# A four-layer block: router layer and second norm as one pipeline over tiles, with attention's first four weight pieces made beside it

**Profiler page.** One profiled execution on the slowest core, in us unless ns is written; L12 is line 12 of the kernel. 1 busy time (PEld: TensorE's weight loads), 2 busy tenths in 40 slices (PEclk: granted clock), 3 DMA queues, 4 the chain that ended last, 5 costly groups with the idle time before them and its releaser, 6 DMA issues. The chain is left out here.

```text
span 3099.1 us, 52266 instructions
## 1 busy us (share of the span) xinstructions
PE 2935.0 (95%) x16968; PEld 2252.1 (73%) x16968; DVE 1857.1 (60%) x3164; ACT 1785.8 (58%) x3121; POOL 994.8 (32%) x956
## 2 busy tenths in 40 slices
PE   3499999999999999999999996799999999999997
PEld 3377777777777777777777765588888888888875
DVE  4266767767667666667667663355555555555555
ACT  1277677777777776777777761344444444344443
POOL 0235344444445354353444352220211102011003
PEclk9699999999999999999999996899999999999998
DMA  1301001111111110111010000110101101011000
GB/s 64 95 31 50 30 24 46 31 31 37 38 32 43 31 42 26 31 53 31 29 39 31 29 2 25 55 43 20 47 20 34 41 20 41 20 41 34 20 28 31
DMA packets 57819, 109.57 MB, mean 35 GB/s; under 512 B 24705, under 2 KB 30209, under 8 KB 57601
## 3 DMA queue, kind: packets, MB, share of 16 engines
q1 hardware_dynamic: 57600, 106.78, 10.9%
HBM read 100.92 MB, written 5.83 MB: 34 GB/s over the span
## 5 line engine op out<-in xcount | busy, mean ns | idle before, releaser
L729 DVE SCALAR_TENSOR_TENSOR hs<-pj,cw,hs 128x511 f32<-128x511 f32 (+2 forms) x384 | 287.4, 748 | 157.1 <-ACT hs L659 147.9
L1322 ACT ACTIVATE probs<-a_s,nmax 128x128 f32<-128x128 f32 (+3 forms) x256 | 135.2, 528 | 382.0 <-DVE nmax L1359 381.3
L822 POOL TENSOR_TENSOR yb<-hst,cf 128x512 f32<-128x512 f32 x128 | 138.9, 1086 | 585.2 <-ACT hst L692 578.8
L73 PE MATMUL pj<-xh,whs_h 128*128 128x512 f32 x512 | 228.9, 447 | 51.2 <-POOL whs_l L815 41.4
L765 DVE TENSOR_TENSOR M<-M,cbm 128x512 f32<-128x512 f32 x256 | 240.4, 980 | 6.2 <-ACT M L701 4.5
L73 PE MATMUL ob<-wo_h,gh 128*128 128x512 f32 x512 | 232.9, 455 | 3.5 <-issue 2.0
L697 ACT ACTIVATE M<-lb 128x512 f32<-128x512 f32 x256 | 152.6, 596 | 118.7 <-PE lb L594 118.1
L755 DVE TENSOR_TENSOR xdt<-tb,cf 128x512 f32<-128x512 f32 x128 | 88.5, 692 | 214.2 <-issue 174.4
L75 PE MATMUL pj<-xh,whs_l 128*128 128x512 f32 x512 | 205.1, 401 | 0.0
L74 PE MATMUL pj<-xl,whs_h 128*128 128x512 f32 x512 | 203.7, 398 | 0.0
L837 POOL TENSOR_TENSOR yb<-yb,sgate 128x512 f32<-128x512 f32 x128 | 177.6, 1388 | 78.1 <-DVE yb L775 65.4
(11 more groups left out here) (286 smaller groups left out, 8353.6 us busy)
## 6 DMA issues: line engine op xcount, KB each, us to landing
raw<-in_scan_pieces SPq DMA_DIRECT2D x96, 512.0 KB, 3.3
araw<-in_attention_pieces SPq DMA_DIRECT2D x64, 512.0 KB, 3.3
nrow<-scratch_n_row SPq DMA_DIRECT2D x384, 2.0 KB
raw<-in_bc_pieces SPq DMA_DIRECT2D x16, 256.0 KB, 2.6
scratch_coef<-coef SPq DMA_DIRECT2D x1, 2112.0 KB, 9.6
cf<-scratch_coef SPq DMA_DIRECT2D x16, 132.0 KB, 2.2
x_raw<-in_xT SPq DMA_DIRECT2D x1, 2048.0 KB, 7.8
acc<-in_x SPq DMA_DIRECT2D x1, 2048.0 KB, 14.0
```

What stands on the lines that cost most here:

```text
L73: pe.matmul(out, sh, mh, start=first and i == 0, stop=False)
L729: dve.scalar_tensor_tensor(out[:, shift:], bank[:, 0:SEQ - shift], w[:, 3 - shift:4 - shift], out[:, shift:], ALU.mult, ALU.add).then_inc( ...
L822: pool.tensor_tensor(yb[i % 4][:, :, :], hst[i % 2][:, :, :], coef(half, SKIP, 0), ALU.mult).then_inc(skip_ready, 1)
L1322: act.activation(probs[i % NZ][:, :], sb_[i % 2][:, 0:width], ACT.Exp, bias=nmax[:, i:i + 1], accum_out=rsum[:, i:i + 1]).then_inc(s_read[ ...
```

**Starting point.**

| What | Value |
|---|---|
| time, median of 3 | 3101.55 us (3100.39 to 3102.17) |
| the profiled execution | 3100.85 us, its span 3099.1 us |
| TensorE busy | 2935.0 us, 95% of the span |
| VectorE, ScalarE, GpSimd busy | 1857.1, 1785.8, 994.8 us |
| mean granted TensorE clock | 0.973 of full speed |
| slices 25 and 26 of 40 (77.5 us each) | TensorE busy 6 and 7 tenths, clock 0.6 and 0.8 |

**Reference program.**

```python
x = layernorm(x + scan_layer(x))                 # first layer, 60% of the time
# router layer, x is [1024, 512]
base_out = x @ W_base.T + b_base
logits   = x @ W_router.T + b_router             # 8 experts
weights  = sparsemax(logits)                     # sort, cumsum, support, tau, max(z - tau, 0)
h        = einsum('bsd,edr->bser', x, lora_A)    # rank 16
x = layernorm(x + base_out + einsum('bser,bse,ero->bso', h, weights, lora_B))
# attention: 32 heads of 128, causal, sequences of 512; weights come in pieces of 512 KB
x = layernorm(x + softmax(mask(q @ k.T * scale)) @ v @ wo)
x = layernorm(x + x @ W.T + bias + low_rank_update(x))
```

**Patch.**

`router_layer` is now called inside `attention`, behind attention's buffers and helpers. Both norms around it use `TileNorm`: VectorE makes the statistics, GpSimd the scale and shift (four small operations), ScalarE applies them. Every engine has a written-out order over tiles: turn and low-rank product of tiles 0 to 3, then turn, base product of tile t - 4 and low-rank product for tiles 4 to 7, then experts, base products 4 to 7 and the turns of the second norm. The base products have four PSUM banks instead of two. The sparsemax is done in two halves of four tiles. The low halves of the router's weights are made on GpSimd instead of VectorE, and the small weights are loaded before the large ones. Attention's first four weight pieces are loaded and split within this block (ScalarE and GpSimd). The buffer for the last layer's W takes the place of `vals` instead of `wq`, so that its load is issued after the last `mix` instead of the last `q`.

```diff
@@ router_layer: class Norm goes, TileNorm (until now used by the last layer alone) is used in its place @@
+        nb, hb, ob = ([S.ps(f"r_{name}{i}") for i in range(n)] for name, n in (("n", 2), ("h", 2), ("o", 4)))
+        before, last = TileNorm(S, "norm1"), TileNorm(S, "norm2")
...
+            sp.dma_start(rawa[:, :, 0:NR], D["loraA"].rearrange("(k p) o -> p k o", p=P)).then_inc(a_full, 16)
+            sp.dma_start(rawa[:, :, NR:], D["routerT"].rearrange("(k p) o -> p k o", p=P)).then_inc(a_full, 16)
+            sp.dma_start(router_b[:, :], row_on_all(D["router_b"])).then_inc(b_full, 16)
             sp.dma_start(raw[:, :, :], D["baseT"].rearrange("(k p) o -> p k o", p=P)).then_inc(w_full, 16)
-            sp.dma_start(rawa[:, :, 0:NR], D["loraA"].rearrange("(k p) o -> p k o", p=P)).then_inc(w_full, 16)
-            sp.dma_start(rawa[:, :, NR:], D["routerT"].rearrange("(k p) o -> p k o", p=P)).then_inc(w_full, 16)
+            sp.dma_start(base_b[:, :], row_on_all(D["base_b"])).then_inc(b_full, 16)
             sp.dma_start(lora_b[:, :], D["loraB"]).then_inc(b_full, 16)
-            sp.dma_start(base_b[:, :], row_on_all(D["base_b"])).then_inc(b_full, 16)
-            sp.dma_start(router_b[:, :], row_on_all(D["router_b"])).then_inc(b_full, 16)
+            for n in range(PRELOADED):
+                load_piece(sp, 0, n)
...
+            def scale(n, first, end):
+                before.pool_scale(pool, consts, n, first, end)
+            def w_low(k):
+                pool.wait_ge(w_hi, 1 + k + 1)
+                pool.tensor_tensor(w["l"][:, k, :], raw[:, k, :], w["h"][:, k, :].bitcast(F), ALU.subtract).then_inc(w_lo, 1)
+            def bias(t):
+                if t == 0:
+                    pool.wait_ge(b_full, 48)
+                pool.wait_ge(turned, t + 1)
+                pool.tensor_tensor(tile(t), tile(t), base_b[:, :], ALU.add).then_inc(biased, 1)
+            def scale_last(t):
+                last.pool_scale(pool, consts, t, t, t + 1)
+            for n, value in enumerate((LN_EPS, -0.5, -1.0)):
+                pool.memset(consts[:, n:n + 1], value).then_inc(made, 1)
             for k in range(NE):
-                pool.memset(kcol[:, :, k:k + 1], float(k + 1)).then_inc(kmade, 1)
-            norm.pool(pool)
-            pool.wait_ge(b_full, 48)
-            for t in range(NT):
-                pool.wait_ge(norm.turned, t + 1)
-                pool.tensor_tensor(K.acc[:, t, :], K.acc[:, t, :], base_b[:, :], ALU.add).then_inc(biased, 1)
+                pool.memset(kcol[:, :, k:k + 1], float(k + 1)).then_inc(made, 1)
+            pool.wait_ge(made, 3 + NE)
+            scale(0, 0, 1)
+            scale(1, 1, 2)
+            pool.wait_ge(w_hi, 1)
+            pool.tensor_tensor(wa["l"][:, :, :], rawa[:, :, :], wa["h"][:, :, :].bitcast(F), ALU.subtract).then_inc(w_lo, 1)
+            scale(2, 2, 4)
+            scale(3, 4, 6)
+            scale(4, 6, 8)
+            for k in range(KD):
+                w_low(k)
+            for n in (0, 1):
+                low_piece(pool, 0, n)
+            for t in range(4):
+                bias(t)
+            low_piece(pool, 0, 2)
+            bias(4)
+            low_piece(pool, 0, 3)
+            bias(5)
+            scale_last(0)
+            bias(6)
+            scale_last(1)
+            bias(7)
+            for t in range(2, NT):
+                scale_last(t)
...
+            def turn(t):
+                pe.wait_ge(before.x_ready, t + 1)
+                if t >= 2:
+                    pe.wait_ge(x_lo, t - 1)
+                for k in range(KD):
+                    done = pe.transpose(nb[t % 2][:, k * P:(k + 1) * P], K.acc[:, t, k * P:(k + 1) * P], K.ident[:, :])
+                done.then_inc(turned, 1)
...
+            def turn_last(t):
+                pe.wait_ge(last.x_ready, t + 1)
+                pe.wait_ge(x_lo, NT + t - 1)
...
+            def low_rank(t):
+                pe.wait_ge(w_lo, 1)
+                pe.wait_ge(x_lo, t + 1)
+                if t >= 2:
+                    pe.wait_ge(h_read, t - 1)
+                split3(pe, hb[t % 2][:, 0:NH], [(x(t, k), (wa["h"][:, k, :], wa["l"][:, k, :])) for k in range(KD)]).then_inc(h_ready, 1)
+            def base(t):
+                if t >= 4:
+                    pe.wait_ge(added, t - 3)
+                for k in range(KD):
+                    if t == 0:
+                        pe.wait_ge(w_lo, 1 + k + 1)
+                    split3(pe, ob[t % 4][:, :], [(x(t, k), (w["h"][:, k, :], w["l"][:, k, :]))], first=k == 0, last=False)
+            def h_turn(t):
+                pe.wait_ge(h_scaled, t // HT + 1)
+                if t < 2:
+                    pe.wait_ge(h_read, NT)
+                else:
+                    pe.wait_ge(ht_read, t - 1)
+                pe.transpose(hb[t % 2][:, 0:P], h_of(t), K.ident[:, :]).then_inc(ht_ready, 1)
+            def experts(t):
+                if t == 0:
+                    pe.wait_ge(b_full, 48)
+                pe.wait_ge(ht_read, t + 1)
+                pe.matmul(ob[t % 4][:, :], hT[t % 2][:, :], lora_b[:, :], start=False, stop=True).then_inc(o_ready, 1)
+            for t in range(4):
+                turn(t)
+                low_rank(t)
+            for t in range(4, NT):
+                turn(t)
+                base(t - 4)
+                low_rank(t)
+            h_turn(0)
+            h_turn(1)
+            experts(0)
+            experts(1)
+            base(4)
+            h_turn(2)
+            experts(2)
+            base(5)
+            h_turn(3)
+            h_turn(4)
+            experts(3)
+            base(6)
+            turn_last(0)
+            h_turn(5)
+            experts(4)
+            base(7)
+            turn_last(1)
+            h_turn(6)
+            experts(5)
+            turn_last(2)
+            h_turn(7)
+            experts(6)
+            turn_last(3)
+            experts(7)
+            for t in range(4, NT):
+                turn_last(t)
...
+            apply(0)
+            act.wait_ge(a_full, 32)
+            act.activation(wa["h"][:, :, :], rawa[:, :, :], ACT.Copy).then_inc(w_hi, 1)
+            apply(1)
+            x_high(0)
+            apply(2)
+            apply(3)
+            x_high(1)
+            h_copy(0)
+            x_high(2)
+            h_copy(1)
+            apply(4)
+            x_high(3)
+            apply(5)
+            h_copy(2)
+            for k in range(KD):
+                w_high(k)
+            x_high(4)
+            apply(6)
+            apply(7)
+            h_copy(3)
+            for t in range(5, NT):
+                x_high(t)
+                h_copy(t - 1)
+            h_copy(NT - 1)
+            for n in (0, 1):
+                high_piece(act, 0, n)
+            ht_copy(0)
+            ht_copy(1)
+            high_piece(act, 0, 2)
+            ht_copy(2)
+            high_piece(act, 0, 3)
+            ht_copy(3)
+            apply_last(0)
+            ht_copy(4)
+            apply_last(1)
+            x_high(NT)
+            ht_copy(5)
+            apply_last(2)
+            x_high(NT + 1)
+            ht_copy(6)
+            apply_last(3)
+            x_high(NT + 2)
+            ht_copy(7)
+            for t in range(3, NT):
+                if t + 1 < NT:
+                    apply_last(t + 1)
+                x_high(NT + t)
...
+            def sparsemax(half):
+                tiles = slice(half * HT, (half + 1) * HT)
+                zz, src = z[:, tiles, :], zs[:, tiles, :]
+                sorted_z = src
...
+            def scale_h(half):
+                dve.wait_ge(h_read, (half + 1) * HT)
+                hh = h[:, half * HT * NE:(half + 1) * HT * NE, :]
+                dve.tensor_tensor(hh, hh, wt[:, :, :].rearrange("p t e -> p (t e)").unsqueeze(2).broadcast_to([P, HT * NE, RANK]),
+                                  ALU.mult).then_inc(h_scaled, 1)
+                dve.wait_ge(h_scaled, half + 1)
...
+                last.vector_stats(dve, tile(t), t)
+            for t in range(4):
+                stats(t)
+            x_low(0)
+            stats(4)
+            x_low(1)
+            stats(5)
+            logits(0)
+            x_low(2)
+            stats(6)
+            logits(1)
+            x_low(3)
+            stats(7)
+            logits(2)
+            logits(3)
+            x_low(4)
+            sparsemax(0)
+            scale_h(0)
+            x_low(5)
+            logits(4)
+            x_low(6)
+            logits(5)
+            x_low(7)
+            logits(6)
+            logits(7)
+            sparsemax(1)
+            scale_h(1)
+            for t in range(4):
+                add(t)
+            for t in range(4, NT):
+                x_low(NT + t - 4)
+                add(t)
+            for t in range(4, NT):
+                x_low(NT + t)
...
@@ attention @@
+        def early(g, n):
+            return is0(g) and n < PRELOADED
...
+        def load_piece(sp, g, n):
+            after(sp, w_ready, g, len(APIECES), n - 2)
...
```

(188 more changed lines are left out.)

55 lines of the change are left out of this document (14 added, 41 removed).

**Estimate beforehand.** Bound: the stage from last scan addition to attention's first projection, with GpSimd's serial chain behind the last logits. Terms 7, 21, 30, 2, 31 and 4 to 6 give about 95 instead of 114.5 us: 3082 us, range 3071 to 3092.

**Outcome.** Change in run time: -0.65%.

| | before | after |
|---|---|---|
| time, median | 3100.97 us | 3080.69 us (3079.8 to 3083.12, 4 runs) |
| ratio, with 95% interval | | 0.9935 (0.9918 to 0.9953) |
| span of the profiled execution | 3099.1 us | 3078.2 us |
| last scan addition over | 1863.6 us | 1864.8 us |
| attention's first projection starts | 1978.1 us | 1957.9 us |

The kernel became 20.3 us faster; the prediction was 3082 us. In the profiled executions the stage gives 21.4 us. The scan before it ended 1.2 us later and attention with the last layer took 0.7 us less (1121.0 to 1120.3 us); together that is the 20.9 us between the spans. The scan is the same in both; its end scatters from 1863.6 to 1865.5 us over the kernels run here. The last layer's W, loaded later now, costs nothing: from attention's last addition (start) to the end it was 44.85 us before and is 44.65 us now.

The account below looks back on a forecast made before the run.

Parts of the forecast that it names:

- scan's end to the first low-rank product: Start of the router stage, from the last scan addition to the first low-rank product: 7 us.
- tiles 0 to 3, one after another: First four router tiles, each doing turn, split and low-rank product in sequence: about 5 us a tile, 21 for four.
- four tiles of turn, base and low-rank product: Router tiles 4 to 7, with turn, base and low-rank products: 4 times 6 to 9, 30 us.
- to the first weight piece on GpSimd: Behind the last logits, until GpSimd's first attention weight piece: 2 us.
- GpSimd from there to its last scale step: Four piece halves at 2.35, eight bias additions at 1.29, eight scale steps of about 1.45 us: together 31 us.
- to attention's first projection: End of the stage: the last tile's addition, turn and split, 4 to 6 us.
- The strongest way to a slower kernel: TensorE's interleaved mix never earns full clock: base product 5.5 us instead of 2.8, about 3108 us; slower given 0.02.
- GpSimd's serial chain of 31 us: Behind the last logits, GpSimd does piece halves, bias additions and scale steps one after another, together 31 us.
- Both waits that the prediction saw fall away: First statistics waiting for router weights, about 10 us; attention's wait for wv_l, 10.8 us, now overlapping base and expert matmuls.
- The last layer's late load: The last layer's W, loaded later, should stay hidden behind the last output matmuls.

**Why the total was right and two of its terms were not.**

**Main cause.** The change took the stage between the scan and attention's first projection from 114.5 to 93.1 us, and nearly all of this lies at its end: from the start of the router layer's last addition to attention's first projection it was 28.2 us and is 7.7 us, because half of the second norm's tiles are turned and split by then and the first weight pieces lie ready. Up to the last logits the kernel gained 3.3 us, with four of the eight base products now in that part; from there to the last addition it lost 2.4 us, although only four base products are left: that is the second wrong term below.

Each of three parts carries a share, measured by undoing it alone: the second norm interleaved with the expert and base matmuls 9.2 us (3089.9 us with the norm behind them), attention's early weight pieces 6.2 us (3079.7 against 3073.5 us, both with GpSimd kept off VectorE's sparsemax), the early start of the first statistics 4.7 us (3085.4 us with VectorE waiting for the base weights first, which brings back 7.4 of the 10.5 us by which they start earlier). The last figure is the least certain: there the runs of the two kernels overlap (3081.5 to 3089.4 us against 3079.8 to 3083.1), in the other two pairs they don't; the stage of the profiled execution was 6.6 us longer. That the three add up to about the 20.3 us gained is no proof that they are independent: taken away from the kernel as it stands, the pieces cost 8.3 us. The sparsemax in two halves, the four PSUM banks, the base products among the low-rank products and the weights' low halves on GpSimd weren't tried alone.

**What the sum said and what came.** Times in us, from the profiled execution:

| Term | predicted | measured |
|---|---|---|
| scan's end to the first low-rank product | 7 | 6.1 (1864.8 to 1870.9) |
| tiles 0 to 3, one after another | 21 | 18.2 (to 1889.1) |
| four tiles of turn, base and low-rank product | 30 (6 to 9 each) | 20.7 (to 1909.8) |
| to the first weight piece on GpSimd | 2 | 1.6 (to 1911.4) |
| GpSimd from there to its last scale step | 31 | 41.7 (to 1953.2) |
| to attention's first projection | 4 to 6 | 4.7 (to 1957.9) |
| together | about 95 (the terms give 95 to 97) | 93.1 |

**The first wrong term: the interleaved tiles.** The prediction gave them 6 to 9 us each, leaving open whether TensorE would earn its full clock. It did: the granted clock was 0.50 in the low-rank products of the first four tiles, rose during the first base product and stood at 1.00 in the other three tiles, so that the first took 7.0 us and each of the others 4.5 us. The strongest way to a slower kernel, a clock of 0.50 all through, didn't come about.

**The second wrong term: GpSimd's serial chain of 31 us.** The step that failed is that GpSimd alone sets the pace behind the last logits. Its work is what the prediction added up, even a little less: 9.4 us of pieces, 10.0 of biases and 8 scale steps of about 1.2 us. The scale steps were sized a little high, at 1.45 us. But it stood still for 12.8 us in between (8.4, 2.7, 0.9 and 0.9 us), because VectorE and then TensorE were late. VectorE's second sparsemax, 16 small operations that weren't in the sum at all, took 13.0 us where they take 3.4 us by themselves: six that read two tensors from SBUF and started while GpSimd worked, and one operation with a single SBUF tensor and a constant, lasted until the GpSimd operation running beside them was over. TensorE, which needs VectorE's additions to free its PSUM banks, stood 11.3 us, and its clock was 0.50 when it went on. Holding GpSimd back until the sparsemax was over, one added wait, brought 3073.5 us, 7.2 us less; the wait of 8.4 us was gone, the later ones came to 3.9 us, and GpSimd's chain then took 32.9 us. Leaving the second sparsemax out with GpSimd's work unchanged brought 3071.7 us.

The trace of the kernel before already had a sign of it. Its sparsemax ran while GpSimd rested: 16 operations, on twice the elements, in 3.8 us. But one of the norm's applies on VectorE, the one that ran beside GpSimd's first bias addition, took 1.48 us, and the other fifteen 0.51 to 0.55 us. VectorE and GpSimd in the timeline of the kernel before:

```profile
1887.65 0.52 DVE L874 TENSOR_SCALAR acc<-acc,norm_mv,norm_rstd 128x512 f32<-128x512 f32 x1
...
1888.88 1.48 DVE L874 TENSOR_SCALAR acc<-acc,norm_mv,norm_rstd 128x512 f32<-128x512 f32 x1
```

```profile
1888.81 10.04 POOL L965 TENSOR_TENSOR acc<-acc,base_b 128x512 f32<-128x512 f32 x8
```

The Trainium skill, in SBUF — State Buffer, section SBUF: two separate sides, says that VectorE and GpSimd share one pair of SBUF ports as an exclusive lock, which a VectorE operation in a two-port mode or with two SBUF inputs wants, and that the loser blocks for the whole instruction. The trace agrees: operations with two SBUF inputs took up to 2.27 us instead of 0.19, while the reduce, the reciprocal and the additions that read one operand from PSUM kept their 0.19, 0.18 and 0.69 us. By the same rule GpSimd should lose as well where VectorE is first. Behind the last logits the rows don't show it, the bias additions took 1.26 to 1.29 us on average in every kernel; in attention they do, a little: a piece half that started 0.14 us into a TENSOR_SCALAR on VectorE took 2.61 us instead of 2.40. These are VectorE's and GpSimd's rows in the timeline of the kernel after:

```profile
2044.46 0.48 DVE L1570 TENSOR_SCALAR probs<-probs,rinv 128x512 f32<-128x512 f32 x1
```

```profile
2044.60 2.61 POOL L1384 TENSOR_TENSOR wv_l<-araw,wv_h 128x1024 fp32r<-128x1024 f32 x1 [4.56 <-ACT wv_h L1380]
```

**What was right.** Both waits that the prediction saw fall away fell away: the first statistics start 0.3 us after the scan's last addition instead of 10.8, and the 10.8 us wait for a weight piece at attention's start became one of 2.7 us for GpSimd's mask. The last layer's late load stayed hidden. The total, 3082 us against 3080.7, owes its closeness to luck: two large errors cancel, 9.3 us too much for the interleaved tiles and 10.7 us too little for GpSimd's chain, beside 2.8 us too much for the first four tiles.

**What to carry to other kernels.**

A chain of small VectorE operations on SBUF tensors must be checked for what GpSimd does at the same time: here, next to back-to-back GpSimd operations, it advanced by little more than one operation for each of GpSimd's. A held operation counts as busy and not as waiting, so compare its duration with that of the same operation elsewhere. And a wait that holds GpSimd back can pay. When parts of a change are priced by undoing them, look whether taking one out moves another's work into a new collision; here removing the weight pieces moved the biases beside the first sparsemax. And add up every engine's chain between two events, the short one too, before naming the one that sets the pace.

**What the runs showed of the hardware that was not expected.**

- VectorE operations of 0.16 to 0.19 us were held for up to 2.27 us by a GpSimd subtraction of 2.3 to 2.4 us and for about 1.2 us by each bias addition of 1.25 us; GpSimd's bias additions changed by less than 0.05 us on average. A chain of sixteen VectorE operations, seven of them held, grew from 3.4 to 13.0 us.
- Base products with turns and low-rank products between them kept TensorE at clock 1.00 (1895 to 1910 us), while turns and low-rank products alone, with short pauses between the tiles, stayed at 0.50 from 1870 to 1890 us. In the kernel before, low-rank products without a pause stayed at 0.50 as well (1895 to 1910 us, TensorE busy throughout). After 11.3 us without work the next base product started at 0.50 and took 5.3 us instead of 2.8.
